# Feed-forward gate and last product computed with tokens on the rows, so the mixed result needs no transpose

## The diff under test

The gate's product and the last product of the feed-forward part are made per 128-token tile, with the tokens as the stationary side and the 128x128 weight moving (`token_product`). Their results have tokens on the rows, so `tail_mix` and `end_mix` of TensorE go away, and the moments and the last normalization read `mix_t` in SBUF instead of `sbank` in PSUM. The orders of steps on TensorE, ScalarE, VectorE and GpSimd are also rearranged throughout, with the start of `body` moved from after the gate projections to within them. All arithmetic stays the same otherwise.

```diff
             def tail_x2(b):
...
                 need(pe, x2n_ready, b, NT, NT)
-                need(pe, n3_ready, b, NT, 0)
+                need(pe, mix_ready, b, 1, 0)
...
+            def token_product(dst, n, src, tiles_of):
+
+                for t in tiles_of:
+                    mm = pe.matmul(dst[:, P * t:P * t + P], src[:, P * t:P * t + P], wm_t[:, n, :], start=True, stop=True)
+                return mm
+
             def tail_r(b):
                 need(pe, relu_ready, b, 1, 1)
-                pe.matmul(sbank[:, :], wm_t[:, 0, :], xr, start=True, stop=True).then_inc(mr_ready, 1)
+                token_product(sbank, 0, xr, range(NT)).then_inc(mr_ready, 1)
 
             def tail_v(b):
                 need(pe, kact_ready, b, 1, 1)
                 need(pe, rt_ready, b, 1, 1)
-                pe.matmul(sbank[:, :], wm_t[:, 2, :], k_act[:, :], start=True, stop=True).then_inc(mv_ready, 1)
-
-            def tail_mix(b):
-                need(pe, mix_ready, b, 1, 1)
-                transposes(sbank, lambda t: mix_t[:, P * t:P * t + P]).then_inc(mix_tr, 1)
+                token_product(sbank, 2, k_act, range(NT)).then_inc(mv_ready, 1)
...
             def end_r(h):
                 pe.wait_ge(last["xr"], h + 1)
-                product_half(last_r[h], 0, xr, h, last["mr"])
+                token_product(last_r[h], 0, xr, range(NT)[tiles(h)]).then_inc(last["mr"], 1)
...
-                product_half(last_v[h], 2, k_act, h, last["mv"])
-
-            def end_mix(h):
-                pe.wait_ge(last["mix"], h + 1)
...
-                transposes_half(last_mix[h], lambda t: mix_t[:, P * t:P * t + P], h, last["mix_tr"])
+                token_product(last_v[h], 2, k_act, range(NT)[tiles(h)]).then_inc(last["mv"], 1)
...
             def body(b, par, two):
+                project_g(b - 1, 1 - par, 2)
+                project_g(b - 1, 1 - par, 3)
+                transpose_den(b - 1)
+                transpose_x(b)
+                project_g(b - 1, 1 - par, 4)
+                project_g(b - 1, 1 - par, 5)
+                transpose_z(b - 1)
+                project_g(b - 1, 1 - par, 6)
+                project_g(b - 1, 1 - par, 7)
                 project_k(b, par, 0)
...
                 if two:
                     tail_v(b - 2)
                 project_out(b - 1, 2)
                 project_out(b - 1, 3)
                 project_out(b - 1, 4)
                 project_g(b, par, 0)
-                if two:
-                    tail_mix(b - 2)
+                project_q(b, par, 7)
...
                 end_k(0)
+                end_r(0)
                 end_k(1)
-                end_r(0)
+                end_v(0)
                 end_r(1)
-                end_v(0)
                 end_v(1)
-                end_mix(0)
-                end_mix(1)
...
             def moments_mix(b):
-                need(dve, mix_tr, b, 1, 1)
+                need(dve, mix_ready, b, 1, 1)
                 need(dve, n3_ready, b, NT, 0)
-                moments(lambda t: sbank[:, P * t:P * t + P], stats3, mv3, st3, var3, b)
+                moments(lambda t: mix_t[:, P * t:P * t + P], stats3, mv3, st3, var3, b)
```

More of the change, by code:

```diff
@@ L407, in numerators @@
                         need(pe, gz_ready, b, NC, NC)
+                    else:
+                        need(pe, th_ready, b, NC, NC)
+                        need(pe, z_ready, b, 1, 1)
                 else:
@@ L491, in end_v @@
                     pe.wait_ge(last["xr"], 1)
-                product_half(last_v[h], 2, k_act, h, last["mv"])
-            def end_mix(h):
-                pe.wait_ge(last["mix"], h + 1)
-                if h == 0:
-                    pe.wait_ge(last["xk"], 2)
-                    pe.wait_ge(last["xr"], 2)
-                transposes_half(last_mix[h], lambda t: mix_t[:, P * t:P * t + P], h, last["mix_tr"])
+                token_product(last_v[h], 2, k_act, range(NT)[tiles(h)]).then_inc(last["mv"], 1)
             def first():
                 centre("k", 0)
+                centre("k", 1)
                 transpose_x(0)
-                centre("k", 1)
                 project_k(0, 0, 0)
@@ L522, in first @@
                 add_ktx(0, 3)
-                centre("v", 0)
+                add_ktx(0, 4)
                 project_q(0, 0, 2)
                 project_q(0, 0, 3)
+                add_ktx(0, 5)
+                add_ktx(0, 6)
+                centre("v", 0)
                 centre("v", 1)
-                add_ktx(0, 4)
                 project_q(0, 0, 4)
                 project_q(0, 0, 5)
-                transpose_wm()
-                add_ktx(0, 5)
-                add_ktx(0, 6)
                 add_ktx(0, 7)
@@ L559, in body @@
                 broadcast_z(b - 1, 3, ybank[2:4])
+                broadcast_z(b - 1, 4, ybank[2:4])
                 add_ktx(b, 0)
-                broadcast_z(b - 1, 4, ybank[2:4])
                 project_k(b, par, 4)
                 project_k(b, par, 5)
+                broadcast_z(b - 1, 5, ybank[2:4])
                 add_ktx(b, 1)
-                broadcast_z(b - 1, 5, ybank[2:4])
                 broadcast_z(b - 1, 6, ybank[2:4])
+                add_ktx(b, 2)
+                broadcast_z(b - 1, 7, ybank[2:4])
+                add_ktx(b, 3)
+                if two:
+                    tail_x2(b - 2)
                 project_k(b, par, 6)
                 project_k(b, par, 7)
-                broadcast_z(b - 1, 7, ybank[2:4])
-                if two:
-                    tail_x2(b - 2)
-                add_ktx(b, 2)
-                add_ktx(b, 3)
                 numerators(b - 1, 0, ybank[2:4])
+                add_ktx(b, 4)
                 project_q(b, par, 0)
-                add_ktx(b, 4)
+                project_q(b, par, 1)
                 add_ktx(b, 5)
-                project_q(b, par, 1)
-                add_ktx(b, 6)
                 numerators(b - 1, 1, ybank[2:4])
-                project_q(b, par, 2)
-                project_q(b, par, 3)
-                add_ktx(b, 7)
                 if two:
                     tail_k(b - 2)
-                numerators(b - 1, 2, ybank[2:4])
+                project_q(b, par, 2)
                 project_out(b - 1, 0)
-                project_out(b - 1, 1)
+                add_ktx(b, 6)
+                project_q(b, par, 3)
                 if two:
                     tail_r(b - 2)
+                numerators(b - 1, 2, ybank[2:4])
                 project_q(b, par, 4)
                 project_q(b, par, 5)
+                add_ktx(b, 7)
+                project_out(b - 1, 1)
+                project_q(b, par, 6)
                 numerators(b - 1, 3, ybank[2:4])
@@ L611, in body @@
                 project_g(b, par, 1)
[L612 to L620, removed]
-            def final():
+            def final():
+                transpose_den(B - 2)
+                project_g(B - 2, 0, 2)
+                project_g(B - 2, 0, 3)
+                transpose_x(B - 1)
+                project_g(B - 2, 0, 4)
+                project_g(B - 2, 0, 5)
+                transpose_z(B - 2)
+                project_g(B - 2, 0, 6)
+                project_g(B - 2, 0, 7)
                 project_k(B - 1, 1, 0)
+                broadcast_z(B - 2, 0, ybank[2:4])
                 project_k(B - 1, 1, 1)
-                broadcast_z(B - 2, 0, ybank[2:4])
                 broadcast_z(B - 2, 1, ybank[2:4])
@@ L648, in final @@
                 add_ktx(B - 1, 5)
-                add_ktx(B - 1, 6)
-                numerators(B - 2, 1, ybank[2:4])
                 tail_k(B - 3)
                 project_q(B - 1, 1, 2)
+                project_out(B - 2, 0)
+                numerators(B - 2, 1, ybank[2:4])
                 project_q(B - 1, 1, 3)
-                numerators(B - 2, 2, ybank[2:4])
-                project_out(B - 2, 0)
                 project_out(B - 2, 1)
                 tail_r(B - 3)
+                add_ktx(B - 1, 6)
+                numerators(B - 2, 2, ybank[2:4])
+                project_q(B - 1, 1, 4)
+                project_q(B - 1, 1, 5)
+                project_out(B - 2, 2)
+                add_ktx(B - 1, 7)
+                project_out(B - 2, 3)
                 numerators(B - 2, 3, ybank[2:4])
-                project_out(B - 2, 2)
-                project_out(B - 2, 3)
-                project_q(B - 1, 1, 4)
+                tail_v(B - 3)
+                project_q(B - 1, 1, 6)
+                project_q(B - 1, 1, 7)
                 project_out(B - 2, 4)
-                add_ktx(B - 1, 7)
-                tail_v(B - 3)
                 project_out(B - 2, 5)
                 project_out(B - 2, 6)
-                project_q(B - 1, 1, 5)
-                project_q(B - 1, 1, 6)
                 ktv(B - 1, 0)
                 ktv(B - 1, 1)
-                project_q(B - 1, 1, 7)
                 project_out(B - 2, 7)
-                tail_mix(B - 3)
                 project_g(B - 1, 1, 0)
@@ L687, in final @@
                 broadcast_z(B - 1, 1, ybank[0:2])
```

(175 more changed lines are left out.)

114 lines of the change are left out of this document (48 added, 66 removed).

## What the kernel has to compute

```python
# x: (8, 512, 128); 16 heads of 64; _layernorm over the last axis, eps 1e-5
def attn(x, Wq, Wk, Wv, Wg, bg, Wo):
    q, k, v = heads(x @ Wq), heads(x @ Wk), heads(x @ Wv)
    g = sigmoid(heads(x @ Wg + bg))
    q, k = elu(q) + 1.0, elu(k) + 1.0
    kv = einsum('bhnd,bhne->bhde', k, v)
    z = 1.0 / clip(einsum('bhnd,bhd->bhn', q, k.sum(axis=-2)), 1e-06)
    out = einsum('bhnd,bhde->bhne', q * 64 ** -0.5, kv) * z[..., None] * g
    return merge_heads(out) @ Wo
def ffn(x, W_r, W_k, W_v, mu_r, mu_k):
    x_prev = x shifted by one token, zeros first
    xr, xk = mu_r * x + (1 - mu_r) * x_prev, mu_k * x + (1 - mu_k) * x_prev
    r = sigmoid(xr @ W_r.T)
    k_act = square(relu(xk @ W_k.T))
    return r * (k_act @ W_v.T)
x = x + _layernorm(attn(_layernorm(x), ...))
x = x + _layernorm(ffn(_layernorm(x), ...))
```

## The kernel as it stood

| what | value |
|---|---|
| time, median of 3 runs | 393.33 us (392.52 to 393.8) |
| the profiled execution: time, span | 392.86 us, 391.0 us |
| granted TensorE clock, mean over the span | 0.986 of full speed |
| PE (matmul) busy | 365.7 us, 94% |
| DVE busy | 282.9 us, 72% |
| ACT busy | 268.3 us, 69% |
| POOL busy | 230.0 us, 59% |

### Its profile

The page is one execution under the profiler, slowest core; times in us unless marked ns, Lnnn a source line. Parts: engine busy times, 40 slices in busy tenths (PEclk is TensorE's granted clock), DMA queues, the critical chain, the costliest instruction groups (busy, mean ns, idle before and its releaser), DMA issues.

```text
span 391.0 us, 6894 instructions
## 1 busy us (share of the span) xinstructions
PE 365.7 (94%) x1933; PEld 239.6 (61%) x1933; DVE 282.9 (72%) x713; ACT 268.3 (69%) x481; POOL 230.0 (59%) x250
## 2 busy tenths in 40 slices
PE   2999999999999999999999999999999999999934
PEld 1656665766656765666656765666656765664512
DVE  6698498658866787768866787768866787578665
ACT  1775986569665895678765896669765987468531
POOL 1453368626765576556775576566775567525933
PEclk9999999999999999999999999999999999999958
DMA  8400100100000200002000200002000100001001
GB/s 312 111 0 3 54 2 0 56 1 1 2 2 1 80 3 1 2 14 68 0 0 0 80 0 0 0 0 83 1 2 0 54 3 1 2 0 54 2 2 54
DMA packets 16491, 10.22 MB, mean 26 GB/s; under 512 B 2000, under 2 KB 15824, under 8 KB 16464
## 3 DMA queue, kind: packets, MB, share of 16 engines
q1 hardware_dynamic: 16176, 9.12, 7.9%
q10 hardware_dynamic: 288, 0.79, 0.6%
HBM read 7.80 MB, written 2.10 MB: 25 GB/s over the span
## 4 chain that ended last, share of the span: by engine, by line
PE 85%; DVE 7%; ACT 3%; issue 2%; DMA 2%; POOL 0%; DVEq 0%; SPq 0%; ACTq 0%; POOLq 0%
PE bank L259 21%; PE bank L260 18%; PE bank L261 18%; PE bank L416 8%; PE bank L265 5%; PE bank L379 4%; PE bank L401 3%; DVE k L1185 2%; PE bank L342 2%; PE bank L447 2%; DMA tail<-in_L_attn_Wk_dram 2%; PE bank L451 2%; PE bank L456 2%; ACT e L776 1%; PE bank L468 1%
## 5 line engine op out<-in xcount | busy, mean ns | idle before, releaser
L1619 POOL TENSOR_TENSOR o_lo<-gate_out,o_hi 128x512 fp32r<-128x512 f32 x64 | 80.9, 1286 | 38.9 <-ACT o_hi L820 38.8
L1613 POOL TENSOR_TENSOR k_lo<-k,k_hi 128x512 fp32r<-128x512 f32 x64 | 82.2, 1305 | 35.7 <-ACT k_hi L782 28.6
L790 ACT ACTIVATE e<-bank,minus 128x512 f32<-128x512 f32 x64 | 43.1, 686 | 27.0 <-PE bank L261 26.8
L1191 DVE SCALAR_TENSOR_TENSOR q<-e,bank 128x512 f32<-128x512 f32 x64 | 42.4, 681 | 26.4 <-ACT e L790 26.3
L820 ACT ACTIVATE o_hi<-gate_out 128x512 fp32r<-128x512 f32 x64 | 40.3, 630 | 28.8 <-DVE gate_out L1240 19.3
L1234 DVE SCALAR_TENSOR_TENSOR gate_out<-gate_out,bank 128x512 f32<-128x512 f32 x64 | 41.8, 682 | 12.6 <-PE bank L401 12.4
L1240 DVE TENSOR_TENSOR gate_out<-gate_out,bank 128x512 f32<-128x512 f32 x64 | 41.6, 681 | 10.2 <-PE bank L416 10.1
L1185 DVE SCALAR_TENSOR_TENSOR k<-e,bank 128x512 f32<-128x512 f32 x64 | 42.8, 685 | 8.1 <-ACT e L776 7.5
L801 ACT ACTIVATE gate_out<-bank,bias 128x512 f32<-128x512 f32 x64 | 43.4, 693 | 7.0 <-PE bank L261 6.7
L776 ACT ACTIVATE e<-bank,minus 128x512 f32<-128x512 f32 x64 | 42.8, 685 | 7.3 <-PE bank L261 6.2
L1580 POOL TENSOR_TENSOR var_eps<-mv,eps 128x4 f32<-128x4 f32 x29 | 5.8, 200 | 57.6 <-DVE mv L1115 57.6
(11 more groups left out here) (144 smaller groups left out, 788.0 us busy)
## 6 DMA issues: line engine op xcount, KB each, us to landing
x_in<-in_L_attn_x_dram SPq DMA_DIRECT2D x8, 256.0 KB, 3.1
x_res<-in_L_attn_x_dram SPq DMA_DIRECT2D x8, 256.0 KB, 3.2
out_dram<-y_out SPq DMA_DIRECT2D x7, 256.0 KB, 2.3
cst<-in_consts_dram ACTq DMA_DIRECT2D x1, 640.0 KB, 6.1
tail<-in_L_attn_Wk_dram SPq DMA_DIRECT2D x1, 512.0 KB, 6.3
tail<-in_L_attn_Wq_dram SPq DMA_DIRECT2D x1, 512.0 KB, 6.8
tail<-in_L_attn_Wg_dram SPq DMA_DIRECT2D x1, 512.0 KB, 7.6
tail<-in_L_attn_Wv_dram SPq DMA_DIRECT2D x1, 512.0 KB, 8.5
```

Of the source, the lines that this page charges most:

```text
L790: act.activation(e[:, c % RING, :], ybank[c % 2][:, :], ACT.Exp, bias=minus1[:, 0:1]).then_inc(eq_ready, 1)
L1191: dve.scalar_tensor_tensor(q[:, c, :], e[:, c % RING, :], 1.0, ybank[c % 2][:, :], ALU.min, ALU.max).then_inc(q_ready, 1)
L1613: pool.tensor_tensor(k_lo[:, i % RING, :], k[:, i % RING, :], k_hi[:, i % RING, :].bitcast(F32), ALU.subtract).then_inc(klo_ready, 1)
L1619: pool.tensor_tensor(o_lo[:, c % RING, :], o[:, c, :], o_hi[:, c % RING, :].bitcast(F32), ALU.subtract).then_inc(olo_ready, 1)
```

## Expected

The prediction took TensorE to bound the middle of the kernel. From 393.3 us it took 1.7 us for the middle, 0.8 us for the last sequence and 1 us for shorter waits, giving 389.8 us, range 386.0 to 395.0.

## Measured

Change in run time: -1.2%.

The changed kernel takes 388.31 us (median of four runs, 387.73 to 388.89) against 393.11 us before (four runs). The ratio is 0.9877 with a 95% interval of 0.9854 to 0.9901, so it is faster by 4.8 us. The profiled execution took 388.89 us with a span of 387.1 us.

What follows compares the result with a forecast made beforehand.

Steps and rivals of the forecast that it cites:

- the transposes of the middle: Middle of the kernel: removing four transposes of the mixed result saves 0.44 us for each of 7 sequences, 3.1 us together.
- The price of a small product: Gate and last products: eight 128-column matmuls at 0.12 us cost 0.10 us more than two wide ones, 1.4 us for 14.
- The strongest way to the other side: Both products: each weight load shows its full 188 ns, 9 us more, giving 397.4 us; chance of slower overall 0.23.
- TensorE as the limit, so that its work counts in full: Middle: TensorE is busy 49.75 of 50 us, so its time per sequence is what counts; net saving 1.7 us.
- The end: Last sequence: transposes go from the chain and v0 comes before r1 in the product row, about 0.8 us saved.
- the transposes leaving the chain: Last sequence: the transposes of the mixed result, 0.45 us, no longer stand in the chain.
- The new orders: Rearranged steps take away some of TensorE's short waits, about 1 us saved, with a risk in both directions.

Runs made afterwards that it cites:

- the function changed in the old orders: Kernel before with small per-token products and no transposes of the mixed result, every engine's step order kept: 392.46 us against 393.39 us.
- the new orders alone: Kernel before with steps rearranged on all engines, including the last steps, but wide products and transposes kept: 393.63 us, ratio 1.0008.

## Review

### Why the prediction was right, and which of its steps missed

**The main cause.** The kernel is 4.8 us faster by its medians and 4.0 us by its two traces. In the traces, 3.4 us of it comes from shorter sequences (43.62 us instead of 44.20 us in the steady state), and 0.8 us from a last sequence that ends sooner after its last output matmul. Of the 0.58 us a sequence, 0.37 us is TensorE work (four transposes of 0.11 us go, and the eight small matmuls of each of the two products cost 0.03 to 0.04 us more than the two wide ones); 0.21 us is shorter waits, as the new orders alone gave a sequence of 43.99 us. The work counts in full only because the orders changed too. With the function changed in the old orders the kernel took 392.46 us, 0.9 us less than before; in the new orders, with the last steps ordered as before, the same edit took it from 392.29 to 389.42 us, 2.9 us.

**Where the forecast held.** It was 389.8 us, and faster; the range of 386.0 to 395.0 us held the 388.31 us measured. It named the transposes of the middle (3.1 us) and about 0.8 us at the end, and both sizes were found. That the sum came out near is in part luck. It took the saved work to come out whole whatever the order, which fails in the old orders (0.9 us came with the function changed alone), and the rearrangement happened to cover the wait that the forecast hadn't looked for.

**The price of a small product.** It was put at 0.10 us above a wide one, 1.4 us for 14, from the distance of half-width tiles. Measured it was 0.03 to 0.04 us, 0.5 us for 14. That term was sized three times too large, and accounts for 0.9 us of the 1.5 us by which the forecast was too high. The distance of the 128-column transposes, 0.11 us, was the better guide: 8 x 0.11 = 0.88 us, against 0.86 + 0.03 = 0.89 us. The Trainium skill says on its page "TensorE: Matmul & The Clock Gate", in "Step-by-step: what each phase is for", that weight loads are pulled ahead of matmuls in flight when their row groups don't conflict or when they go to the background weight buffer. The trace agrees that loads run ahead: loads recorded at 200 ns fed matmuls 0.11 us apart.

**The strongest way to the other side.** Every weight load showing in full, 9 us in all, didn't happen. With the transposes out and the products kept wide the kernel took 392.29 us, with the small products 392.46 us, and the two traces together put the difference of a product at 0.04 us.

**TensorE as the limit, so that its work counts in full.** This step of the prediction, that TensorE is the limit in the middle and its saved work comes out whole, failed as it was put. It was read from a busy time of 49.75 us in a window of 50, and that reading can't carry it: matmuls recorded at 0.39 to 0.40 us start 0.23 us apart, so a wait of up to 0.16 us between two of them disappears in the busy time, and a matmul that starts behind a wait can be recorded longer (0.47 us), which hides some more. In the old orders 0.37 us of work a sequence was removed and only 0.13 us came out. The other 0.24 us was a wait of the last output matmul for the low part of the last gated tile, which hangs on a ring of four slots: the tile before it can't be rounded before the third output step is done, and from there ScalarE and GpSimd need 3.3 us. With six slots and nothing else changed, a sequence took 43.86 us in place of 44.07 us and the kernel 391.49 us in place of 392.46 us, which is 2.0 us under the kernel before in place of 0.9 us. The new orders put one more q projection (0.7 us) between the third output step and the last one, which covers the wait with four slots. The Trainium skill says in "Perfetto Trace Analysis", "Tensor Engine Instruction (MATMUL, LD_WEIGHTS)", that the end the profiler gives for a TensorE instruction is an estimate; the overlapping durations here agree.

**The end.** The forecast put about 0.8 us there. That was right in size, but half of it had been put down to the transposes leaving the chain, and this step failed. Without them and with the old order, what follows the last output matmul stayed at 21.19 us against 21.15 us before. VectorE mixed both halves before it took the first moments, so the transposes had run beside it but for a named wait of 0.17 us. VectorE's centring of four tiles also became shorter, 0.84 us from SBUF in place of 1.09 us from PSUM. Neither shortened the end, in which VectorE then waits 0.40 us for GpSimd's reciprocal standard deviation of the second half. The order of the last steps brought most of the gain: the changed kernel with the old order of these steps alone was 4.1 us under the kernel before in place of 4.8 us, and what follows its last output matmul took 21.0 us in place of 20.34 us. Some 0.3 us of the 0.8 us lies ahead of these steps. From the last output matmul to the first of the last products it was 9.77 us before and 9.48 us after, and 9.49 us with the old last steps. There GpSimd starts on the first variance 0.1 us after VectorE's moments in the changed kernel, and 0.4 us after them in the kernel before; why is open.

**The new orders.** They were put at about 1 us. Alone, with the last steps as before, they brought 1.3 us (392.29 against 393.54 us). As a term that is simply added they fall short: with the function's 0.9 us in the old orders and 0.7 us for the last steps the sum is 2.9 us, and all edits together brought 4.8 us. The traces show where 1.2 us of the missing 1.9 us lie: over the seven distances between sequences the function alone gave 0.8 us, the orders alone 1.4 us, and both 3.4 us. That fits the wait for the last gated tile, which the function alone runs into. With six slots in the old orders the seven distances were 2.1 us shorter than before, 1.3 us more than with four. Another 0.7 us lies in the last sequence, from its transposes of the denominators to its last output matmul: that took 21.1 us before, 21.8 us with the new orders alone, and 21.2 us with the function alone and with both. Which wait it is there is open.

### What to carry to other kernels

When an engine looks fully busy, measure the distance from start to start of its instructions and of the same step in two rounds before counting removed work in full: a wait shorter than the recorded overlap, here 0.16 us, doesn't show. When work is removed from the busiest engine, look for the producer that this work was covering, here a chain through a ring of slots, and either move other work into its place or give the ring more slots. Where a result is only transposed to be used with its other axis on the rows, try swapping the stationary and the moving side: with 128x128 tiles in fp32 it cost 0.03 to 0.04 us a product here and saved transposes of 0.44 us.

### What the runs showed of the hardware that was not expected

- Eight fp32 matmuls of 128 columns, each with its own 128x128 weight load recorded at about 200 ns, took 0.03 to 0.04 us more than two of 512 columns, which take 0.86 us. Both move the same columns.
- After tiled matmuls (the numerators, products in 64x64 tiles, L416) the first full-size matmul takes longer. In the chain of waits of the kernel before (start us, us, what) a 512-column matmul is 0.23 us, and the one right after the numerators 0.43 us:

```profile
363.33 1.02 PE bank L416 x8
364.35 0.43 PE bank L259
...
366.33 0.23 PE bank L260
```

The Trainium skill says in "TensorEngine Tiling (Array Packing)", "Key Properties", that a change of the tiling mode drains TensorE. The trace shows 0.2 us more at such a change; whether the drain is all of it no run here shows, as the first wide matmul behind eight small full-size ones takes 0.32 us too.
